# One ViT layer on one core: attention rows loaded in another place, two waits moved, value batches made when due

**Profiler page.** The page is one execution under the profiler, slowest core; times in us unless marked ns, Lnnn a source line. Parts: engine busy times, 40 slices in busy tenths (PEclk is TensorE's granted clock), DMA queues, the critical chain, the costliest instruction groups (busy, mean ns, idle before and its releaser), DMA issues.

```text
span 2886.8 us, 121986 instructions
## 1 busy us (share of the span) xinstructions
PE 2550.3 (88%) x55860; PEld 1222.1 (42%) x55860; DVE 846.4 (29%) x1246; ACT 2564.7 (89%) x2732; POOL 785.5 (27%) x1424
## 2 busy tenths in 40 slices
PE   7988888888898999888989998889899988899997
PEld 3443333333343444433434444334344443455554
DVE  5751111111113333211233342112333421244410
ACT  4769999999998999999989999999899999744553
POOL 2113333333323333333333333332333333100000
PEclk9989999999999999999999999999999999999999
DMA  5540111010011110011111100111110000301010
GB/s 136 178 163 11 33 35 31 31 31 30 30 40 34 30 32 30 29 48 32 40 34 32 32 29 29 50 33 37 34 32 31 29 29 31 118 28 32 17 34 19
DMA packets 65896, 125.29 MB, mean 43 GB/s; under 512 B 10034, under 2 KB 55180, under 8 KB 63892
## 3 DMA queue, kind: packets, MB, share of 16 engines
q1 hardware_dynamic: 63324, 110.93, 12.2%
q0 software_dynamic: 2048, 6.43, 0.6%
HBM read 67.30 MB, written 51.30 MB: 41 GB/s over the span
## 4 chain that ended last, share of the span: by engine, by line
ACT 49%; PE 25%; issue 19%; DMA 4%; DVE 1%; SPq 1%; POOL 1%; ACTq 0%; POOLq 0%
ACT shared L843 48%; PE ps L712 6%; PE ps L720 6%; PE ps L748 5%; PE ps L669 3%; PE ps L666 2%; DMA halves<-att_rows 2%; PE ps L696 1%; DMA k_halves<-halves 1%; DVE std L964 1%; POOL ln L911 1%; DMA ln_rows<-ln 0%; PE ps L610 0%; SPq L458 0%; DMA band_rows<-band_sb 0%
## 5 line engine op out<-in xcount | busy, mean ns | idle before, releaser
L843 ACT ACTIVATE shared<-ps 128x1179 f32<-128x1179 f32 x2167 | 2247.2, 1297 | 36.0 <-PE ps L666 28.3
L748 PE MATMUL ps<-shared,va 64*32 64x393 f32 x25600 | 1577.2, 500 | 1.8 <-issue 1.1
L925 POOL TENSOR_TENSOR shared<-shared,e_all 128x310 f32<-128x310 f32 (+19 forms) x1344 | 727.4, 554 | 1571.5 <-ACT shared L843 1565.0
L669 PE MATMUL ps<-qa,ka 48*32 48x393 f16 (+2 forms) x15200 | 728.5, 319 | 149.3 <-ACT shared L843 148.3
L666 PE MATMUL ps<-qa,ka 51*32 51x393 f16 (+8 forms) x13184 | 659.2, 315 | 104.2 <-ACT shared L843 103.7
L748 PEld LDWEIGHTS ps<-shared,va 64*32 64x32 f32 x25600 | 620.8, 139 | 32.7 <-issue 6.6
L669 PEld LDWEIGHTS ps<-qa,ka 48*32 48x32 f16 x15200 | 230.5, 90 | 630.5 <-ACT shared L843 618.4
L666 PEld LDWEIGHTS ps<-qa,ka 51*32 51x32 f16 x13184 | 208.0, 89 | 662.4 <-ACT shared L843 653.4
L1002 DVE COPY xc<-ps 128x393 f32<-128x393 f32 x64 | 36.4, 569 | 1105.5 <-PE ps L748 1105.5
L861 ACT ACTIVATE qa<-ps,b 128x393 f32<-128x393 f32 x256 | 136.4, 586 | 82.2 <-PE ps L712 82.2
L1010 DVE RECIPROCAL sq<-sq 128x393 f32<-128x393 f32 x64 | 167.3, 2615 | 2.2
(11 more groups left out here) (141 smaller groups left out, 1344.8 us busy)
## 6 DMA issues: line engine op xcount, KB each, us to landing
qa<-q_halves SPq DMA_DIRECT2D x64, 196.5 KB
ka<-k_halves SPq DMA_DIRECT2D x64, 196.5 KB
att_rows<-std SPq DMA_DIRECT2D x64, 196.5 KB, 3.2
v_rows<-v_sb SPq DMA_DIRECT2D x4, 1600.0 KB, 6.8
va<-v_rows SPq DMA_DIRECT2D x32, 200.0 KB, 16.0
ln_rows<-ln SPq DMA_DIRECT2D x32, 196.5 KB, 5.7
q_halves<-halves SPq DMA_DIRECT2D x32, 196.5 KB, 3.0
k_halves<-halves SPq DMA_DIRECT2D x32, 196.5 KB, 4.4
```

The lines of the kernel that those rows point to most:

```text
L669: last = nc.tensor.matmul(out[x:y, cut:W], ka[r:r + 48, par, k0 + x:k0 + y], qa[r:r + 48, par, q0 + cut:q0 + W], start=True, stop=True, ti ...
L748: last = nc.tensor.matmul(ps[quad:quad + 32, O_PS + half, 0:W], va[r:r + 64, par, :, kt], pr[r:r + 64, g % SLOTS_PR, j], start=(kt == 0), ...
L843: nc.scalar.activation(pr[:, g % SLOTS_PR, 0:m], ps[:, b0:b0 + m, 0:W], ACT.Exp, scale=1.0 / (LIFT * LIFT)).then_inc(s_exp, 1)
L925: nc.gpsimd.tensor_tensor(p, p, e_all[0:keys, n % HEADS, t:t + z - a], ALU.mult).then_inc(s_biased, 1)
```

**Timings so far.**

| what | value |
|---|---|
| time, median of 3 | 2893.42 us (2885.08 to 2893.7) |
| the profiled execution's own time, its span | 2888.52 us, 2886.8 us |
| granted TensorE clock, mean | 0.984 |
| TensorE busy | 2550.3 us (88%) |
| ScalarE busy | 2564.7 us (89%) |
| ScalarE exponential, line 843 | 2247.2 us, 2167 instructions, 206.4 to 2496.7 us |
| value matmuls, line 748 | 1577.2 us, 25600 records |
| score matmuls, lines 669 and 666 | 728.5 and 659.2 us |
| VectorE, GpSimd busy | 846.4 us (29%), 785.5 us (27%) |

**Computes.**

```python
h = tok(x, W, b, cls)                                  # (4, 3137, 128)
y = layernorm(h)
q, k, v = split_heads(y @ Wq), split_heads(y @ Wk), split_heads(y @ Wv)
attn = softmax(einsum('bhsd,bhtd->bhst', q, k) * scale + pos_bias)
h = h + merge(einsum('bhst,bhtd->bhsd', attn, v)) @ Wo
y = layernorm(h)
pooled = sum(y * softmax(y @ attn_w + attn_b, axis=1), axis=1)
g = top2_normalised(softmax(pooled @ gate_w + gate_b))
eo = gelu(gelu(y @ w1[e] + b1[e]) @ w2[e] + b2[e])     # for the two experts e
h = h + sum_e g[e] * eo
```

**Modification.** The loads of attention rows (chunks 4 to 7 of the image before) are issued ahead of the wait for the end of the current head and the loads of the head after next. The rule with six groups goes: every due batch is made at once, also beside a guest and as a second in a group. TensorE's wait for the last drain moves from ahead of the expert units to the first late guest (unit 3). ScalarE gets a GELU of one column behind the last exponential.

```diff
-HOLD = 6
+            warm = sbuf(ctx, "warm", [P, 1])
+            s_warm = semaphore(held, "f_warm")
...
                 for n in range(NBH):
                     b, into = n // HEADS - 1, n % HEADS
                     store_half(n, 0)
-                    if n + 2 < NBH:
-                        sp.wait_ge(s_o, at(2 * n + 2))
-                        load_head(n + 2)
                     if b >= 0 and into == 1:
                         load_attention(b, 4)
                         load_attention(b, 5)
                     if b >= 0 and into == 2:
                         load_attention(b, 6)
                         load_attention(b, 7)
+                    if n + 2 < NBH:
+                        sp.wait_ge(s_o, at(2 * n + 2))
+                        load_head(n + 2)
...
                 for g in range(NG + DELAY + AHEAD):
                     if g < NG:
                         scores(g)
-                    turn = 1
                     if g in guest_at:
                         visit(guest_at[g], GMAX * (g % 2) + 2)
-                        turn = 0
-                    while done < NB:
-                        lag = g - group_of[batches[done][-1]] - (done % KT == 0)
-                        if lag < DELAY + AHEAD or (turn == 0 and lag < HOLD):
-                            break
+                    while done < NB and group_of[batches[done][-1]] + (done % KT == 0) <= g - DELAY - AHEAD:
                         values(done)
                         done += 1
-                        turn = 0
                 while done < NB:
                     values(done)
                     done += 1
-                pe.wait_ge(s_o, at(2 * NBH))
                 pe.wait_ge(s_exp, NG)
                 pe.wait_ge(s_guest, (B - 1) * GUESTS)
                 for U in range(B * NU + 1):
                     experts(U)
+                    if U == min(LATE):
+                        pe.wait_ge(s_o, at(2 * NBH))
                     if U in LATE:
                         visit(LATE[U], LATE_PS)
...
+                nc.scalar.activation(warm[:], eps_t[:], ACT.Gelu).then_inc(s_warm, 1)
                 for U in range(B * NU + 1):
```

**Effect.** The kernel now needs 0.87% more time.

| | before | after |
|---|---|---|
| time, median of 4 | 2892.11 us (2885.08 to 2893.7) | 2915.8 us (2913.68 to 2918.09) |
| the profiled execution's own time, its span | 2888.52 us, 2886.8 us | 2916.44 us, 2914.7 us |
| ScalarE exponential: busy, idle ahead of it | 2247.2 us, 36.0 us | 2251.2 us, 62.0 us |
| exponentials, first to last start | 206.4 to 2496.7 us | 205.8 to 2526.0 us |

The ratio is 1.0087 with a 95% interval of 1.0068 to 1.0106: the changed kernel is slower by 0.9%. All of it lies in attention. From the first to the last exponential the time grew from 2290.2 to 2320.2 us, by 30.0 us; behind it about 1.4 us were won. The 0.6 us less ahead of it say nothing, as the first exponential starts at 204.6 to 206.4 us in the six traces of this case.

The account below looks back on a forecast made before the run. The prediction took ScalarE to set the pace in attention, with 2167 exponentials in 2247.2 us, almost back to back. Its terms summed as 2893 - 25 - 3 + 38 + 6 = 2909 us, with a range of 2872 to 2926 us.

Parts of the forecast that it names:

- The earlier attention rows: In attention, at the fifth row chunk of three images: loads issued earlier remove TensorE's three waits, about -25 us on ScalarE.
- The two moved waits: At the end of attention: TensorE's 1.25 us drain wait and ScalarE's 1.28 us table load overlap the last batches, -3 us.
- The batch beside a guest: Between guest and next scores in attention: a due value batch idles ScalarE some 0.57 us, at 66 of 99 guests, +38 us.
- The second batch at a pass start: At about two thirds of 64 pass starts, the held first batch and the second fall due together: 0.15 us each, +6 us.
- The other side: In attention: batch overlaps the guest's and next scores' matmuls, 0.15 us per guest, 10 us in all; 2878 us. Faster by over 0.3%: 0.32.

**Why the forecast of a slower kernel came true, and which terms were off.**

The main cause of the loss is the value batch that TensorE now makes beside a guest, that is, in a group that holds two score units and a matmul of another part of the layer. With the loads and waits of the change kept and the old batch rule put back the kernel took 2854.3 us; allowing the batch beside a guest, and nothing else, made it 2904.2 us, 49.8 us more. ScalarE paces attention with one exponential each 1.04 us, and scores stand at most two groups ahead. Between the first matmul of a two-unit group and the end of the next group's scores, TensorE needed 1.67 us with the guest, and ScalarE stays busy for 1.72 us from there: just enough. The batch makes the 1.67 into 2.37 us, and ScalarE stands idle for 0.70 to 0.76 us, 64 times in the changed kernel's trace, 47.2 us together. TensorE's clock is not the cause: its mean granted clock is 0.989 with the change, 0.989 with the old batch rule put back and 0.984 before. Deferring that batch by one or two groups costs next to nothing, as TensorE has time to spare in ordinary groups: with the old rule, ScalarE's idle time ahead of its exponentials is 7.0 us in all.

The prediction forecast 2909 us, 0.5% slower, by four terms. Their signs held; both costs and the larger gain were put too low.

- **The earlier attention rows, forecast -25 us.** The new place of the loads alone took 31 us off the kernel before. The forecast counted ScalarE's three waits of 8.3 to 9.0 us, and these went. It left out what followed them: TensorE's granted clock was 0.50 for 6.8 to 10.2 us at each of these waits, and four shorter waits of ScalarE behind them made 2.2 us more. Another 1.9 us of the fall of ScalarE's waits, 29.7 us in all (34.6 to 4.9), lie elsewhere.
- **The two moved waits, forecast -3 us.** From the last exponential to the first GELU of the experts 2.6 us went (5.85 to 3.26), so this term was about right. At the start of the last GELU 2.3 us of them were left (371.2 to 368.9 us after the last exponential), and at the end of the span 1.4 us: what comes behind that last GELU took 18.2 us before and 19.1 us after, and 18.3 to 18.8 us in the four other kernels, so the rest is lost in scatter. Between two kernels that differ in these waits and are otherwise alike it was 2.9 us, within their scatter. The Trainium skill, page "ScalarE: Activation LUTs", section "What ACT_TABLE_LOAD costs", gives 1283 ns for the table load and about 1380 ns of drain more for each switch; here the table load shows 1.28 us, starts 0.02 us after the end of the last exponential, and the next activation starts 1.29 us after the load's start, so no further drain stands in this trace.
- **The batch beside a guest, forecast +38 us (66 guests at 0.57 us).** This is the term that was mis-sized most: 49.8 us, 0.76 us for each of 66 guests. The number was right: the changed kernel's trace has a batch behind 66 of 99 guests, and 64 of them show a gap of 0.70 to 0.76 us. What was low is the price of one. The forecast took a batch at 0.65 us, the low end of its 0.65 to 0.73, and deducted a reserve of about 0.07 us (1.74 less 1.67). The next scores moved by 0.70 to 0.72 us, and the reserve was used up by the time between the end of scores and the start of an exponential, 0.05 us where this can be read off, in the kernel with batch and guest exchanged (818.78 to 818.83).
- **The second batch at a pass start, forecast +6 us.** It cost 9.7 us, between the kernel with the batch made ahead of the guest and the kernel with a batch beside a guest but no second one. The forecast's two thirds of 64 pass starts is 43, and the changed kernel's trace has 43 places where two batches follow each other; the price of one was low. In the first image, 572 exponentials take 598.00 us without it and 600.60 us with it, 2.60 us for 11 places or 0.24 us each, where the forecast had 0.15; at that price 43 places make an estimated 10.2 us.

The measured parts are -31 - 3 + 50 + 10 = +26 us. As each is the difference of two kernels in a row that ends with the exchanged one, their sum is that kernel's own difference to the kernel before; the change itself stands at 23.7 us between the medians and 25 us by the ratio. The forecast's sum of +16 us was low since its two costs were low by 16 us and its gains by 6, errors that cancelled in part. The other side that it named, that the batch overlaps the guest and the next scores and costs only 0.15 us, did not come about. The 2878 us that it gave for that side do not follow from its terms either: 2893 - 25 - 3 + 10 is 2875, and 2881 with the 6 us at pass starts. Exchanging guest and batch left the time at 1.0087 of the kernel before, so neither order hides one of the two behind the other.

**What to carry to other kernels.**

Where one engine paces a loop with two buffers of reserve, count the work that the feeding engine does between two deliveries, not its busy share: 88% busy TensorE had no room for a batch and a guest in one group, and room in the next. Spread optional work so that no interval holds two pieces, and let what can wait do so. When a change has several parts, time them apart: here one part alone was worth 31 us, and another took back 50.

**What the runs showed of the hardware.**

Idle time in ScalarE's records understates what is lost when activations overlap in the records. In the undisturbed stream the exponentials of 1179 columns start 1.05 us apart (598.00 us for 572), while a record there is up to 1.47 us long; a lone one is 1.15 us long. At the first late score set in the first image of the changed kernel (251.31 us) the exponential starts 1.53 us after the one ahead, 0.49 us late, and the gap between the two records is 0.07 us. The starts behind it come 1.03 to 1.04 us apart, so a part is won back. Over 572 exponentials with 11 such places 2.60 us were lost, and 0.95 us were visible as gaps in the timeline.

The Trainium skill, page "Perfetto Trace Analysis", section "Optimization Strategy", advises to find the gaps between slices on the engine that matters; that found the 0.7 us gaps here, and the small losses had to be had from the length of equal stretches.

A wait of TensorE cost more than its length. At the three waits for attention rows of the kernel before, 7.1 to 7.8 us each, the granted clock was 0.50 for 10.2, 6.8 and 10.2 us, beginning inside the wait, and a guest took 1.68 us there instead of 0.93.
